# POOL's row operations in the node stages: one on 128x640 or four on 128x160

## The diff under test

Each row operation that POOL does on the 4 x 160 elements of a block in one instruction is done in four instructions, one for each row of 160. The semaphore is raised by the last of the four.

```diff
-                    gp.tensor_tensor(row, row, gates[:, k, :, 0:1].to_broadcast([P, BT, F]), ALU.mult).then_inc(gated, 1)
+                    for j in range(BT):
+                        last = gp.tensor_tensor(row[:, j], row[:, j], gates[:, k, j, 0:1].to_broadcast([P, F]), ALU.mult)
+                    last.then_inc(gated, 1)
                     if l == 2:
                         return
                     gp.wait_ge(gated, gated_count(b))
                     gp.wait_ge(nturned, node_count(l, b))
                     alone(gp, passed["gp"])
                     if l == 0:
-                        gp.tensor_tensor(x, x, row, ALU.add).then_inc(x_added, 1)
+                        for j in range(BT):
+                            last = gp.tensor_tensor(x[:, j], x[:, j], row[:, j], ALU.add)
+                        last.then_inc(x_added, 1)
                     else:
-                        gp.tensor_tensor(x, x, row, ALU.add).then_inc(first_added, 1)
+                        for j in range(BT):
+                            last = gp.tensor_tensor(x[:, j], x[:, j], row[:, j], ALU.add)
+                        last.then_inc(first_added, 1)
                         gp.wait_ge(second_gated, b + 1)
                         gp.wait_ge(first_added, b + 1)
                         alone(gp, passed["gp"])
-                        gp.tensor_tensor(x, x, an3[:, k, :, F:2 * F], ALU.add).then_inc(x_added, 1)
+                        for j in range(BT):
+                            last = gp.tensor_tensor(x[:, j], x[:, j], an3[:, k, j, F:2 * F], ALU.add)
+                        last.then_inc(x_added, 1)
```

## What the kernel has to compute

```python
for layer in (L0, L1, L2, L3):
    x = _layernorm(x + layer(x, ...), axis=-1)

# inside a layer
msg = weight(edge) * lin(x)[edge_src] * edge_attr      # edge stage
agg = segment_sum(msg, edge_dst, num_segments=N)       # edge stage
# node stage: what comes back, by layer
L0:  cos(angle) * sc(x) + sin(angle) * conv(agg)       # angle = agg @ W3 * attr
L1:  sc(x) * attr + conv(agg) * attr
L2:  sc(x) + alpha * conv(agg)                         # alpha = mean @ Wa * attr
L3:  C_S * sc(x) + C_X * (l2_a(agg) * attr + l2_c(agg) * crystal) * mask
```

## The kernel as it stood

| | |
|---|---|
| median of 3 runs | 5194.69 us (5194.27 to 5204.38) |
| profiled execution: time / span | 5209.58 us / 5207.9 us |
| PE busy | 3975.5 us (76%) |
| DVE busy | 2913.5 us (56%) |
| POOL busy | 2570.7 us (49%), 3126 instructions |
| ACT busy | 2176.7 us (42%) |

### Its profile

The page is one execution under the profiler, slowest core; times in us unless marked ns, Lnnn a source line. Parts: engine busy times, 40 slices in busy tenths (PEclk is TensorE's granted clock), DMA queues, the critical chain, the costliest instruction groups (busy, mean ns, idle before and its releaser), DMA issues. The chain is left out here.

```text
span 5207.9 us, 103936 instructions
## 1 busy us (share of the span) xinstructions
PE 3975.5 (76%) x27044; PEld 3635.6 (70%) x27044; DVE 2913.5 (56%) x10747; ACT 2176.7 (42%) x5797; POOL 2570.7 (49%) x3126
## 2 busy tenths in 40 slices
PE   0788887445547888888988788877887888886776
PEld 0787777444447878887767777776667888885665
DVE  0555554665563444447874344437784544549888
ACT  0232222343442222236762222225664444447777
POOL 0455554555555454440014444443444555548887
PEclk9888888666668888889998788889998999999899
DMA  8411112444444344437861111117772222227776
GB/s 340 144 45 43 40 38 65 139 150 147 148 146 135 117 122 121 118 109 256 299 220 42 38 40 39 36 23 242 257 248 70 62 59 58 52 64 250 258 250 215
DMA packets 469539, 682.78 MB, mean 131 GB/s; under 512 B 212839, under 2 KB 285503, under 8 KB 465673
## 3 DMA queue, kind: packets, MB, share of 16 engines
q1 hardware_dynamic: 333546, 389.79, 24.5%
q0 software_dynamic: 75376, 125.21, 8.7%
q10 hardware_dynamic: 60512, 166.57, 8.1%
HBM read 391.37 MB, written 314.78 MB: 136 GB/s over the span
## 5 line engine op out<-in xcount | busy, mean ns | idle before, releaser
L524 POOL DMA_INDIRECT aggregates<-arena,meta x784 | 795.8, 1015 | 1123.2 <-ACT arena L875 926.0
L704 PE MATMUL bank<-same_all,msg 128*98 (+1 forms) x6272 | 853.3, 296 | 0.1
L937 ACT ACTIVATE arena<-arena,shift,rstd 128x160 f32<-128x160 f32 x1600 | 697.1, 507 | 301.0 <-DVE shift L1197 298.4
L704 PEld LDWEIGHTS bank<-same_all,msg 128*98 128x98 f32 x6272 | 812.0, 185 | 0.6 <-issue 0.6
L871 ACT ACTIVATE w<-bank 1x162 f32<-1x162 f32 (+1 forms) x784 | 256.5, 327 | 1202.6 <-PE bank L737 672.5
L515 POOL DMA_INDIRECT xg<-x_after,meta x588 | 577.2, 982 | 265.5 <-issue 259.1
L737 PE MATMUL bank<-w,arena 98*128 98x32 f32 (+1 forms) x4704 | 695.3, 287 | 0.0
L803 PEld LDWEIGHTS bank<-sc_cols,nT 128*128 128x128 f32 x2400 | 375.0, 229 | 433.0 <-issue 432.7
L737 PEld LDWEIGHTS bank<-w,arena 98*128 98x128 f32 x4704 | 660.8, 212 | 0.0
L803 PE MATMUL bank<-sc_cols,nT 128*128 128x128 f32 (+1 forms) x2400 | 384.9, 314 | 327.7 <-ACT nT L917 327.7
L1114 DVE COPY arena<-bank 98x512 f32<-98x512 f32 x392 | 268.8, 686 | 558.6 <-remote 356.3
(11 more groups left out here) (142 smaller groups left out, 7158.7 us busy)
## 6 DMA issues: line engine op xcount, KB each, us to landing
arena<-aggregates SPq DMA_DIRECT2D x300, 324.0 KB, 3.9
x_after<-arena ACTq DMA_DIRECT2D x300, 320.0 KB, 3.4
arena<-x_after SPq DMA_DIRECT2D x300, 320.0 KB, 3.7
aggregates<-zeros SPq DMA_DIRECT2D x100, 640.0 KB
same_all<-aggregates SPq DMA_DIRECT2D x100, 640.0 KB, 5.0
aggregates<-same_all ACTq DMA_DIRECT2D x4, 8100.0 KB, 72.3
arena<-nodes SPq DMA_DIRECT2D x100, 320.0 KB, 3.0
out<-arena ACTq DMA_DIRECT2D x100, 320.0 KB, 4.0
```

Source lines behind the costliest of these rows:

```text
L524: gp.indirect_dma_start(agg if l < 3 else agg3, at, tot[:, kk % TRING, t, 0:aw[l]], None, bounds_check=NP - 1, oob_is_err=False).then_inc( ...
L704: last = nc.tensor.matmul(bank[5 + t][0:MR, c * P:(c + 1) * P], msg[:, k2, t, c, :], same_all[:, bass.ds(here[t], P)], start=True, stop=True)
L937: last = nc.scalar.activation(row, row, ACT.Identity, bias=shift[:, kk, t:t + 1], scale=rstd[:, kk, t:t + 1])
```

## Expected

The prediction took POOL, full in layer 3, to set or share the pace there. It summed 5195 us before + 130 (layer 3) + 15 (layer 0) + 5 (layer 2) = 5345 us, range 5265 to 5420 us.

## Timing with the edit

The kernel now needs 2.3% more time.

The kernel after takes 5328.33 us (median of 8 runs, 5316.27 to 5341.27), beside 5205.26 us for the kernel before in the same comparison (8 runs, 5194.27 to 5215.9). The ratio is 1.0233 with a 95% interval of 1.0214 to 1.0252: slower by 111 to 131 us. The profiled execution took 5312.93 us, its span is 5311.2 us.

The account below looks back on a forecast made before the run.

Parts of the forecast that it names:

- POOL is full in layer 3, so its added time reaches the end: Layer 3's node stage: POOL, at 5.18 us a block, sets or shares the pace, so added POOL time goes to the end.
- Each further instruction costs 0.145 us: Every split operation on POOL: setup is about 0.145 us, paid three times more for four instructions, 0.435 us.
- 130 us for layer 3: Layer 3's node stage: three split operations add 1.3 us a block, over 100 blocks 130 us.
- The strongest way to no slowdown: Split POOL operations: setup overlaps a long preceding instruction, so time stays 5195 us; chance of within 0.2% was 0.06.
- 15 us for layer 0: Layer 0's node stage: 1.74 us a pair added, mostly absorbed by POOL's waits; irregular waits may let 15 us through.
- 5 us for layer 2: Layer 2's node stage: 0.435 us a block added to one operation TensorE sometimes waited for, about 5 us.

## Looking back

### Why the prediction was right, and where it was off

The main cause of the slowdown: in the node stage of layer 3 POOL sets the pace, and the split makes it pay the setup of an instruction, its cost whatever its size, nine more times a block. The stage grew from 511.3 to 636.9 us, by 125.6 us, and the whole kernel by 123 us (111 to 131).

With only layers 0 and 2 split, layer 3 took 512.3 us, and the kernel 1.001 times the time before (0.9991 to 1.003). POOL's timeline in layer 3 of the kernel before (start, us, line, operation, idle before):

```profile
4902.09 1.54 POOL L621 TENSOR_TENSOR arena<-arena,same_all 128x640 f32<-128x640 f32 x1 [0.20 <-POOL same_all L612]
4903.80 1.53 POOL L625 TENSOR_TENSOR arena<-arena,same_all 128x640 f32<-128x640 f32 x1 [0.17 <-POOL arena L621]
4905.27 0.20 POOL L550 COPY attr<-gate_all 128x24 f32 x1
...
4906.28 1.26 POOL L612 TENSOR_TENSOR same_all<-same_all,gates 128x640 f32<-128x640 f32 x1 [0.27 <-POOL gates L604]
4907.79 1.54 POOL L621 TENSOR_TENSOR arena<-arena,same_all 128x640 f32<-128x640 f32 x1 [0.25 <-POOL same_all L612]
```

- **POOL is full in layer 3, so its added time reaches the end: right.** The trace before shows back-to-back work, 5.18 us a block, with only waits for its own results between. With the three operations of layer 3 cut in two instead of four, POOL had about 0.43 us a block more to do, 43 us in the stage; the stage grew by 41.2 us and the kernel by 0.81% (0.52 to 1.1%). So there was next to no slack. VectorE was close behind: with POOL's second addition left out of the kernel before, the stage fell only to 493.7 us, though 154 us of POOL's work was gone.
- **Each further instruction costs 0.145 us: right.** Measured from the sizes: an addition takes 1.54 us on 640 elements, 0.86 on 320 and 0.52 on 160; four times 0.523 us is 2.09 us, and the four overlap in the records to 1.97, or 0.43 us more than one, 0.144 us for each of three further instructions. The price was read from the distance of two operations on 8 elements, 0.16 us, less the time of 8 elements.
- **130 us for layer 3: right,** 125.6 us in the trace.
- **The strongest way to no slowdown, that setup hides behind a longer instruction before it: did not happen.** The records of neighbours overlap by some 40 ns, before and after alike; the rest is paid even behind instructions of 0.86 us: two additions on 320 elements take 1.69 us where one on 640 takes 1.54.
- **15 us for layer 0: mis-sized; it is nothing that the runs can show.** The mechanism was right: POOL's wait for the aggregates of the next pair fell from 3.65 to 1.85 us a pair and so took up the added 1.74 us. But no irregular waits let any of it through: in the three traces with this layer split the stage took 654.4 to 656.4 us, in the three with it whole 656.9 to 657.4.
- **5 us for layer 2: not decided.** TensorE's waits for POOL's scaling rose from 15.3 us in 17 times to 26.9 us in 27, so the path exists, but the stage took 387.4 us before and 385.7 after. Over the six traces it lies between 382.4 and 391.6 us, and so 5 us can neither be seen nor ruled out there.

The forecast was 150 us more and 123 us were measured. Of the 27 us between them, 15 are the term of layer 0 and some 4 the size of layer 3's. One effect was not in the sum at all: a small VectorE operation is held until POOL's running instruction ends, so shorter instructions on POOL shorten VectorE's waits. In the kernel after, that saves nothing in layer 3, since VectorE then waits for POOL's sum anyway. It shows once POOL is relieved: with POOL's second addition left out, in one trace of each, VectorE's 128x4 operations took 527 ns each beside whole operations and 272 ns beside split ones, and the layer 493.7 and 474.0 us.

### What to carry to other kernels

Price a split by the number of further instructions times the setup of one, read from two tiny independent operations in a row on the same engine, and charge it only to the stages where that engine has no wait for others; here the same edit cost 125.6 us in one layer and nothing that the runs can show in two. Compare the engine's period with the stage's period block by block; POOL is busy 49% of the whole span, and that share hides a stage in which it is full. Where POOL is not the limit, shorter instructions on it may even help VectorE, as in the layer without its second addition.

### What the runs showed of the hardware that was not expected

**A small VectorE operation waits for the end of POOL's running one.** In the kernel before, layer 3, the timeline of VectorE's 128x4 operation with two inputs in SBUF, and that of POOL beside it:

```profile
4899.88 0.81 DVE L1225 SCALAR_TENSOR_TENSOR shift<-mv,rstd 128x4 f32<-128x4 f32 x1
...
4909.91 1.15 DVE L1225 SCALAR_TENSOR_TENSOR shift<-mv,rstd 128x4 f32<-128x4 f32 x1
```

```profile
4899.13 1.54 POOL L625 TENSOR_TENSOR arena<-arena,same_all 128x640 f32<-128x640 f32 x1 [0.17 <-POOL arena L621]
...
4909.50 1.54 POOL L625 TENSOR_TENSOR arena<-arena,same_all 128x640 f32<-128x640 f32 x1 [0.17 <-POOL arena L621]
```

VectorE's operation ends at 4900.69 and 4911.06, POOL's at 4900.67 and 4911.04. So it is throughout the layer: 84 of its 100 operations took more than 200 ns; each of these began while a POOL instruction was running and ended 16 to 26 ns after that one. The wait is counted as busy time. Minimum, median and maximum of this operation in ns: in layer 1, where POOL has none of these operations, in layer 3 before, and in layer 3 after:

```profile
L1225 DVE SCALAR_TENSOR_TENSOR shift<-mv,rstd x100: 144/145/162, 2373.9 to 2698.0; 128x4 f32<-128x4 f32 x100
...
L1225 DVE SCALAR_TENSOR_TENSOR shift<-mv,rstd x100: 143/432/1470, 4692.5 to 5201.4; 128x4 f32<-128x4 f32 x100
```

```profile
L1233 DVE SCALAR_TENSOR_TENSOR shift<-mv,rstd x100: 143/146/474, 4670.8 to 5304.8; 128x4 f32<-128x4 f32 x100
```

The longest record falls with the length of POOL's instruction, from 1.47 us to 0.47 us. VectorE's 128x160 operation, which reads one input from PSUM and one from SBUF, takes 378 ns in both and is not held. The holding goes the other way too: in layer 3 after, 22 of the small operations lie inside the record of one of POOL's first additions, beginning 14 to 32 ns after it; they take 144 to 147 ns, and just these 22 additions take 548 to 571 ns, all others at most 533. The Trainium skill, "SBUF — State Buffer", section "Who interferes with whom", says that a VectorE instruction with two SBUF inputs contends with a GpSimd instruction that reads SBUF, and, in its section "SBUF: two separate sides", that the shared pair of ports is locked for the whole instruction and the loser blocks; these traces agree, with the 16 to 26 ns between the two ends.

**POOL's time for an element differs from one operation to the next.** From 640 and 160 elements, the addition of layer 3 takes 2.1 ns an element, (1541 - 526) / 480, that of layer 0 1.9 ns, (1427 - 496) / 480, and the multiplication by one gate for each row 1.7 ns, (1257 - 456) / 480. Whether the multiplication gains by its operation or by its gate operand, no run here separates. The Trainium skill, "GPSIMD Engine Reference", section "Elementwise — side-by-side cycle accounting", gives about 2.6 cycles an element for a two-input operation, and the Trainium skill, "Advanced Engine Details and Errata", section "Clock Domains", a clock of 1.2 GHz for GpSimd, so 2.2 ns as an estimate: near the addition of layer 3, above that of layer 0 and above the multiplication, where the measured 1.9 and 1.7 ns decide.
